# Layernormed rows kept turned and split in DRAM for the last stage, and a half tile that stacks its high and low parts

### What does this kernel compute?

```python
xn = _layernorm(x, axis=-1)
s = _L0_attn_ref(xn, ...)       # W_in, causal conv, chunked state-space scan, gated RMS norm, W_out
g = _silu(_L0_ffn_ref(xn, ...)) # the mixture below
x = x + s * g

# _L0_ffn_ref: 8 experts of width 352, top 2 of them per token, and one shared expert of width 704
y = jnp.einsum('ne,enh->nh', combine, eo)
sh = _silu(x @ sw_gate) * (x @ sw_up)
y = y + sh @ sw_down
```

### Which lines change?

Stage A stores the turned and split rows `xnT` of each batch in a new DRAM tensor. The last stage loads them as `xT` and has no turns; batch 0's are loaded during stage B. In place of the 8 KB per partition of `xnrow_c`, `xT` is held through stage B, 16 KB per partition. For the shared expert's half tile, the low part of the hidden rows goes to partitions 0 to 63, beside the high part on 64 to 127; the high part of its `down` weights lies on both halves, the low part is zero on 0 to 63. Two matmuls of 128 rows take the place of three of 64.

```diff
+    xnT_dram = nc.dram_tensor("xn_turned", (B, 2, P, KH * L), F32).ap()
...
                     sp.dma_start(xrow[:, :, :], x_tok[(b + 1) % B]).then_inc(x_loaded, 16)
+                    for m in range(2):
+                        sp.dma_start(xnT_dram[b, m], xnT[m][:, :, :].bitcast(F32).rearrange("p k l -> p (k l)")
+                                     ).then_inc(xnT_stored, 16)
...
                         wait_full(act, b, f"xn{c}")
+                        if c == 0:
+                            act.wait_ge(xnT_stored, b * 32 + 32)
                         s.activation(xnT[0][:, c, :], ps(f"xn{c}"), ACT.Copy).then_inc(xnT_hi, 1)
...
-        xnrow_c = keep("c_xnrow", [P, C, H])
...
-                sp.dma_start(down[HALF:P, SF, :], sw_down[SF * P:, :]).then_inc(w_in[2], 16)
+                for half in range(2):
+                    sp.dma_start(down[half * HALF:(half + 1) * HALF, SF, :], sw_down[SF * P:, :]).then_inc(w_in[2], 16)
...
+                    if n == len(w_sets) - 1:
+                        ins = s.activation(hi[0:HALF, B_FULL:B_FULL + H], raw[0:HALF, B_FULL:B_FULL + H], ACT.Copy)
                     ins.then_inc(w_hi, 1)
...
+                v.memset(lo[0:HALF, B_FULL:B_FULL + H].bitcast(F32), 0.0)
...
+        xT_c = [outer.enter_context(nc.sbuf_tensor(f"c_xT_{p}", [P, KH, L], F32R, side="right")) for p in ("hi", "lo")]
...
                 load_expert(sp, we_raw, 1, we_loaded)
-                sp.dma_start(xnrow_c[:, :, :], xn_tok[0]).then_inc(xn0_loaded, 16)
+                for m in range(2):
+                    sp.dma_start(xT_c[m][:, :, :].bitcast(F32).rearrange("p k l -> p (k l)"), xnT_dram[0, m]
+                                 ).then_inc(xT_loaded, 16)
...
-                    sp.wait_ge(xT_full, b * KH + KH)
-                    sp.dma_start(xnrow[:, :, :], xn_tok[after_b]).then_inc(xn_loaded, 16)
+                    sp.wait_ge(gu_full, b * NJ + NJ)
+                    for m in range(2):
+                        sp.dma_start(xT[m][:, :, :].bitcast(F32).rearrange("p k l -> p (k l)"), xnT_dram[after_b, m]
+                                     ).then_inc(xT_loaded, 16)
...
-                for k in range(KH):
-                    turn_into(first_turns[k], k)
                 with pe.Fori(0, B) as b:
-                    pe.wait_ge(xT_lo, b * KH + KH + 1)
+                    pe.wait_ge(xT_loaded, b * 32 + 32)
...
-                            for a, c in PARTS:
-                                ins = te.matmul(psM[:, t % 2, :], hidT[a][h_part(j), j, t * P:(t + 1) * P],
-                                                ws[c][h_part(j), SGU + j * H:SGU + (j + 1) * H],
-                                                start=(m == 0), stop=(m == 3 * NJ - 1))
+                            for a, c in (PARTS if j < SF else ((0, 0), (0, 1))):
+                                ins = te.matmul(psM[:, t % 2, :], hidT[a][:, j, t * P:(t + 1) * P],
+                                                ws[c][:, SGU + j * H:SGU + (j + 1) * H],
+                                                start=(m == 0), stop=(m == 3 * NJ - 2))
...
                     mixer(0)
                     down(0)
-                    for t in range(C):
-                        if t:
-                            down(t)
-                        else:
-                            pe.wait_ge(xn_loaded, b * 16 + 16)
-                        turn(b * KH + KH + t, t)
-                        if t:
-                            mixer(t)
+                    for t in range(1, C):
+                        down(t)
+                        mixer(t)
...
+                        to = hidT[1][:, j, :] if j < SF else hidT[0][0:HALF, j, :]
                         dve.wait_ge(hid_hi, b * NJ + j + 1)
-                        v.tensor_tensor(hidT[1][part, j, :], hid[part, j % 2, :],
+                        v.tensor_tensor(to, hid[part, j % 2, :],
```

More of the change, by code:

```diff
@@ L193, in program @@
             xn_stored = sem("xn_stored")
+            xnT_stored = sem("xnT_stored")
             ln_done = sem("ln_done")
@@ L912, in program @@
                 (w_raw[1], ws[0][:, 0:A_COLS], ws[1][:, 0:A_COLS], 3, ((every, slice(0, A_COLS)),), ()),
-                (w_raw[0], ws[0][:, A_COLS:], ws[1][:, A_COLS:], 6,
+                (w_raw[0], ws[0][:, A_COLS:], ws[1][:, A_COLS:], 7,
                  ((every, slice(B_DVE, B_FULL)),),
@@ L1064, in _ @@
                 v.tensor_copy(token_of[:, :], psR[:, 2, 0:NQ])
+        xT_c = [outer.enter_context(nc.sbuf_tensor(f"c_xT_{p}", [P, KH, L], F32R, side="right")) for p in ("hi", "lo")]
+        xT_loaded = outer.enter_context(nc.semaphore("c_xT_loaded"))
         stage = ExitStack()
@@ L1086, in program @@
             psO = stage.enter_context(nc.psum_tensor("psO", [P, HALVES, 512], F32))
-            xn0_loaded = sem("b_xn0_loaded")
             we_loaded = sem("we_loaded")
@@ L1139, in _ @@
                 sp.wait_ge(we_loaded, 64 * (E + 1))
-                sp.wait_ge(xn0_loaded, 16)
+                sp.wait_ge(xT_loaded, 32)
             @block.gpsimd
@@ L1342, in program @@
             nw_col = sb("nw_col", [P, XT])
-            xnrow = xnrow_c
-            xT = [sb(f"c_xT_{p}", [P, KH, L], F32R) for p in ("hi", "lo")]
+            xT = xT_c
             gate = sb("c_gate", [P, 2, L])
@@ L1363, in program @@
             assert XT == 8 and TOP == 2
-            psT = stage.enter_context(nc.psum_tensor("c_psT", [P, 512], F32))
             psG = stage.enter_context(nc.psum_tensor("c_psG", [P, 2, 2, 512], F32))
@@ L1371, in program @@
             assert NJ > C + 1
-            first_turns = [psG[:, k // 2, k % 2, :] for k in range(KH)]
             nw_loaded = sem("nw_loaded")
@@ L1378, in program @@
             wo_lo = sem("wo_lo")
-            xn_loaded = sem("c_xn_loaded")
             x_loaded = [sem(f"c_x{i}_loaded") for i in range(2)]
@@ L1384, in program @@
             which_done = sem("c_which_done")
-            xT_full = sem("c_xT_full")
-            xT_hi = sem("c_xT_hi")
-            xT_lo = sem("c_xT_lo")
             gu_full = sem("c_gu_full")
@@ L1446, in _ @@
                     sp.wait_ge(y_loaded[t], 16 * (B + 1))
-                sp.wait_ge(xn_loaded, 16 * B)
+                sp.wait_ge(xT_loaded, 32 * (B + 1))
             @block.gpsimd
@@ L1552, in _ @@
                 s = nc.scalar
[L1554 to L1559, removed]
                 act.wait_ge(wo_scaled, 1)
@@ L1594, in _ @@
                     for t in range(C):
-                        turned(b * KH + KH + t, t)
                         act.wait_ge(moe_done, b * C + t + 3)
@@ L1603, in _ @@
                 v = nc.vector
-                for n, (sm, by) in enumerate(((xT_lo, 1), (hid_done, 2), (hid_lo, 2), (yred_done, 1), (sq_full, 2),
+                for n, (sm, by) in enumerate(((hid_done, 2), (hid_lo, 2), (yred_done, 1), (sq_full, 2),
                                               (mix_full, 1), (first_done, 2), (moe_done, 2),
@@ L1609, in _ @@
                     v.memset(nothing[:, n:n + 1], 0.0).then_inc(sm, by)
[L1611 to L1617, removed]
                 dve.wait_ge(wo_loaded, 16)
```

### What does the profiler show before the change?

The page is one execution under the profiler, slowest core; times in us unless marked ns, Lnnn a source line. Parts: engine busy times, 40 slices in busy tenths (PEclk is TensorE's granted clock), DMA queues, the critical chain, the costliest instruction groups (busy, mean ns, idle before and its releaser), DMA issues. The chain is left out here.

```text
span 2027.5 us, 31158 instructions
## 1 busy us (share of the span) xinstructions
PE 1878.6 (93%) x10534; PEld 1541.0 (76%) x10535; DVE 1156.5 (57%) x1895; ACT 837.2 (41%) x1535; POOL 593.9 (29%) x570
## 2 busy tenths in 40 slices
PE   5999999999999999279999999998999999999998
PEld 3777777676868686169888898887777777777776
DVE  5787878777786869943333323332545544544544
ACT  3646464646454655234344434442322222222221
POOL 1334343425161616432323323231211011011000
PEclk9999999999999999579999999999999999999999
DMA  6020201010101010442333233332442243233232
GB/s 209 22 83 0 83 10 72 10 72 10 72 17 66 21 62 23 147 149 81 126 105 104 83 125 111 119 119 69 145 135 88 67 134 105 65 119 117 79 105 93
DMA packets 87058, 173.63 MB, mean 86 GB/s; under 512 B 17152, under 2 KB 31488, under 8 KB 86784
## 3 DMA queue, kind: packets, MB, share of 16 engines
q1 hardware_dynamic: 67056, 136.08, 19.2%
q0 software_dynamic: 11360, 37.23, 5.8%
q10 hardware_dynamic: 8624, 0.10, 0.2%
HBM read 116.75 MB, written 56.62 MB: 86 GB/s over the span
## 5 line engine op out<-in xcount | busy, mean ns | idle before, releaser
L1199 PE MATMUL psG<-xsT_hi,we_hi 128*128 128x256 f32 (+1 forms) x888 | 250.0, 281 | 1.5 <-DVE xsT_lo L1301 1.5
L1199 PE MATMUL psG<-xsT_hi,we_lo 128*128 128x256 f32 (+1 forms) x888 | 249.5, 281 | 0.0
L1199 PE MATMUL psG<-xsT_lo,we_hi 128*128 128x256 f32 (+1 forms) x888 | 249.3, 281 | 0.0
L363 PE MATMUL psD<-xnT_hi,w_in_hi 128*128 128x512 f32 x576 | 229.2, 398 | 0.0
L363 PE MATMUL psD<-xnT_lo,w_in_hi 128*128 128x512 f32 x576 | 228.0, 396 | 0.0
L363 PE MATMUL psD<-xnT_hi,w_in_lo 128*128 128x512 f32 x576 | 228.0, 396 | 0.0
L295 POOL TENSOR_TENSOR seg_rhs_hi<-upto,dA_hi 128x1024 fp32r<-128x1024 f32 x64 | 151.5, 2386 | 244.3 <-DVE dA_lo L713 244.3
L1308 DVE TENSOR_TENSOR hid<-psG,gate 128x256 f32<-128x256 f32 (+1 forms) x111 | 46.3, 422 | 295.2 <-ACT gate L1256 295.2
L669 DVE SCALAR_TENSOR_TENSOR acc<-psD,cw,acc 128x511 f32<-128x511 f32 (+2 forms) x240 | 168.5, 744 | 32.5 <-ACT acc L531 28.9
L1199 PEld LDWEIGHTS psG<-xsT_hi,we_hi 128*128 128x128 f32 (+1 forms) x888 | 160.2, 180 | 3.5 <-issue 1.9
L1199 PEld LDWEIGHTS psG<-xsT_lo,we_hi 128*128 128x128 f32 (+1 forms) x888 | 160.6, 181 | 1.6
(11 more groups left out here) (240 smaller groups left out, 4203.5 us busy)
## 6 DMA issues: line engine op xcount, KB each, us to landing
expert_rows<-eo SPq DMA_DIRECT2D x74, 256.0 KB, 2.5
y_raw<-mixer_y SPq DMA_DIRECT2D x36, 512.0 KB, 3.4
mixer_y<-ybuf SPq DMA_DIRECT2D x32, 512.0 KB, 2.6
xrow<-_attn_hidden_states_dram SPq DMA_DIRECT2D x9, 1024.0 KB, 5.1
c_xnrow<-xn_rows SPq DMA_DIRECT2D x9, 1024.0 KB, 5.9
room<-_attn_hidden_states_dram SPq DMA_DIRECT2D x34, 256.0 KB, 2.7
xn_rows<-xrow SPq DMA_DIRECT2D x8, 1024.0 KB, 4.7
out_dram<-room SPq DMA_DIRECT2D x32, 256.0 KB, 2.0
```

Source lines behind the costliest of these rows:

```text
L363: ins = t.matmul(dst, w[s][:, k, j * P:(j + 1) * P], xnT[m][:, k, :], start=(n == 0), stop=(n == 3 * KH - 1))
L1199: ins = t.matmul(psG[0:rows, j, g, 0:PAIR], we[slot][a][:, c0:c0 + rows], xsT[c][:, k, :], start=(m == 0), stop=(m == 3 * KH - 1))
```

### What were the times without the change?

| what | value |
|---|---|
| time, median of 3 runs | 2026.89 us (2026.85 to 2028.74) |
| the profiled execution's span | 2027.5 us |
| TensorE matmul, busy in the span | 1878.6 us, 93% |
| VectorE, ScalarE, GpSimd busy | 57%, 41%, 29% |
| last stage on TensorE | from 1418.2 us to the end |
| granted TensorE clock, 1460 to 2000 us | 1.00 |
| DMA share, 1460 to 2000 us | 0.26 to 0.36 |

### Did it help?

The kernel now needs 1.6% less time.

The changed kernel takes 1996.57 us, the median of 4 runs from 1994.51 to 2000.06, against 2027.82 us (2026.85 to 2029.0, 4 runs) for the kernel before. The ratio is 0.9844, with a 95% interval of 0.983 to 0.9858: 31 us less.

What follows compares the result with a forecast made beforehand. TensorE's own sequence was taken to set the last stage's pace: 2026.9 - 32.7 (32 token tiles) + 1 (clock dip, put at 0 to 2) + 1 (shared weights' added rows) = 1996.2 us; predicted 1996, range 1990 to 2002.

Steps and rivals of the forecast that it cites:

- The stretch around each token tile: Last stage, last full matmul to second of next block: 1.95 us becomes 0.93, 1.02 us back per tile, 32.7 in all.
- The turns at the start of the stage: Last stage's start: four turns go, projections could begin at 1418.2 instead of 1423.2; counted as nothing, TensorE waits for sums of squares.
- The growth of the wait there: Last stage's start: TensorE's wait for the sums of squares grows by about 5 us.
- The clock after the longer wait: Last stage, after the wait for the sums of squares: the clock may dip a little longer, 0 to 2 us lost.
- The weights' added rows: Between stages: 64 rows more to copy and clear for the shared weights, about 1 us added.
- The new traffic: Per batch, 2 MB more stored in stage A, 2 MB instead of 1 MB loaded in the last stage; counted as nothing.
- The forecast's way to the other side: Late loads or gathered rows, 5 us in each of 8 batches, as much in first stage's stores: 2064 us; slower 0.03.
- The room between down(0) and mixer(1): Last stage, VectorE's chain between these blocks of a batch: about half a microsecond of room, worth at most 0.5 us a batch.

### Why was the prediction right, and where it missed?

The main cause of the measured 31 us is TensorE's shorter sequence in the last stage. That stage is TensorE without a wait from the first sum of squares to the end, and this stretch became 35.4 us shorter (589.9 to 554.5). The period, from one batch's first mixer to the next one's, fell from 74.00 to 69.47 us: 4.53 us, 36.2 us at that rate for 8 batches. The runs divide the 4.53 us: the turns were 1.54 (from 73.52 us with them and `xT` moved, to 71.98 without them and the half tile as it was), the stacked half tile 2.51 (71.98 to 69.47), the place of `xT` 0.48 (74.00 to 73.52). Taken in the other order, with the half tile stacked first and the turns kept, the half tile is 2.34 and the turns 1.71.

- **The stretch around each token tile.** The forecast read it whole, from the last full matmul to the second one of the next block, and gave it 0.93 us after 1.95. It measured 0.93, and the blocks of `down` and `mixer` of a batch together became 4.05 us shorter, where the forecast had 4.09. Reading it whole mattered: three 64-row matmuls against two full ones look like one matmul, 0.23 us, but with the half tile alone unstacked in the changed kernel it was 0.63 us, as TensorE loses 0.20 us going from full matmuls to 64-row ones and 0.19 us coming back. The Trainium skill says on the page "TensorEngine Tiling (Array Packing)", section "Tiling Modes", that a change of tiling mode drains TensorE; the trace agrees in so far as each change costs 0.19 to 0.20 us, and no run tests whether the drain is the reason. On the page "TensorE: Matmul & The Clock Gate", section "Why this matters for your kernels", it says that a matmul of few rows takes as long as a full one; here too, 0.23 us at either height.
- **What the sum left out.** It took only removed instructions. The gate and up groups, whose instructions the change leaves alone, went from 5.68 to 5.60 us because `xT` now starts elsewhere, 0.48 us a batch and by that 3.8 us in all. With nothing but an unused strip of 32 bytes on either side of `xT` the kernel before took 2025.23 us, ratio 0.9982, 3.4 us less than without. No row of before pointed to it; two SBUF layouts have to be compared to see it.
- **The turns at the start of the stage, counted as nothing.** Right. The forecast's reason was the chain from the landing of W_out to the first sum. With ScalarE freed from the high part of W_out the distance from the stage's first projection to the first sum fell from 19.8 to 15.1 us: so it was that chain.
- **The growth of the wait there, about 5 us.** It was 3.0 us (2.96 to 5.97). TensorE began its projections 0.4 us after the stage's start and not 5.0, but the first twelve came every 0.43 us, at a granted clock of 0.50, where before they came every 0.23 us behind the turns, at 1.00. That took 2.4 us. W_out landed 0.8 us later, which went to the wait.
- **The clock after the longer wait, 0 to 2 us.** In the 20 us from the first sum of squares it was granted at 0.85, before at 0.91: some 1.2 us of full clock less. The sum had 1 us. The 2.4 us lost ahead of that sum cost nothing, as the chain was the longer one.
- **The weights' added rows, about 1 us.** VectorE's clear took 0.48 us and ScalarE's copy 0.61 us; stage B started no later (871.3 against 872.2 us). Too small to be told in the time.
- **The new traffic, counted as nothing.** Right: with stores doubled and copies ahead of the loads the kernel took 1994.29 us, against 1996.57. The window for the loads was 38.5 us and not the 43 forecast, with no harm. The forecast's way to the other side, 5 us in each of 8 batches and as much in the first stage, did not come about; by its own terms it adds up to 80 us and not the 70 that it stated, so to some 2074 us.
- **The predicted 1996.2 against 1996.57 us.** The terms did not all meet. The 3.8 us of `xT`'s place was won unseen, and in the profiled run more than that was given back: 0.8 us at the start of the last stage, and 6.4 us in stage B, mostly by a clock that varies from run to run. Stage B took 552.4 us in the changed kernel's profiled run, 545.9 in the one with doubled traffic, and 546.0 before. That run is 3.5 us over the median of its four, so the median had perhaps half of the loss; no profile shows it. The kernel before is also 0.9 us slower in the median of four (2027.82) than the 2026.9 that the forecast started from. The close meeting owes something to all that, and is in part luck.
- **The room between down(0) and mixer(1), up to 0.5 us a batch.** No wait appeared there: the four `mixer` and `down` blocks of a batch run at 0.233 us a matmul throughout.

### What carries over to other kernels?

On the engine that sets the time, price a piece that is to go by the distance between the matmuls on both sides of it, not by the durations of what is removed: 64-row matmuls and transposes cost their neighbours too. A wait that already stands behind a removed piece swallows what it gives, as the chain from W_out did with 5 us of turns at the start of the stage. And when a change moves buffers, read the untouched groups as well: a shift of 32 bytes was worth 0.48 us in 74.

### What did the runs show of the hardware?

- A run of 64-row matmuls between full ones costs 0.20 us on the way in and 0.19 us at its return to full height, seen in two intervals of 0.32 to 0.34 us where 0.23 is usual; the last interval inside the run is the usual 0.23 us. A longer interval is not peculiar to the change of height: in the kernel before, the second full matmul behind a turn's four transposes, which are 128 rows high, also came after 0.32 us (1988.55 to 1988.87), and the one behind it after 0.23.
- The distance between 128x512 matmuls of `F32R` is not one number. With `xT` starting on a multiple of 64 bytes and the weights 32 bytes past one it was 0.233 us; with both 32 bytes past, 0.229 us. It went back to 0.233 in some groups of a kernel with the same addresses, so the address is part of the cause only. The mixers, whose moving operand (W_out) starts 32 bytes past and whose stationary one on a multiple of 64, kept 0.233 us throughout.
- After 11 us of idle at the stage's start TensorE's first twelve matmuls came every 0.43 us at a granted clock of 0.50, the lower of its two levels (1.2 of 2.4 GHz). In stage B the clock fell briefly in one to all of four 100 us windows in different runs of the same code, and the stage's length went with it, 545.9 to 552.4 us.
